# Eight unread products in the last unit of layer 0's attention, and layer 3's feed-forward worked by halves of its hidden width

## The diff under test

In layer 0's attention TensorE makes eight products that nothing reads, of the identity and 256 context columns, in the last unit alone: three ahead of the score's wait, one ahead of the mix's, four ahead of the output product's. They go into a PSUM bank whose last reader is done.

In layer 3's feed-forward the gate and up products, the SiLU, the multiply, the last step of the rounding, the turning and the copy are done in halves of 512 columns. The rounding's last step becomes a plain product with the block scale, which is first written as bfloat16 by one more small operation; the rounding of the stage's input takes the same route. The copy of the very last half goes from ScalarE to VectorE, behind the first tile's addition.

```diff
@@ -356,7 +356,14 @@
                             ins = nc.tensor.transpose(ps_n[:, j, :], normal[:, m % DEPTH, j, :], ident[:])
                         ins.then_inc(g("n_turned"), 1)
+                    def keep_warm(m, count):
+                        if m == UNITS - 1:
+                            for _ in range(count):
+                                mm(ps[:, 0, 0:T], ident[:], CT[:, 0, 0:T], start=True, stop=True)
                     def score(m):
+                        keep_warm(m, 3)
                         pe.wait_ge(g("qk_copied"), m + 1)
                         pe.wait_ge(g("soft_step"), 2 * m)
@@ -374,6 +381,7 @@
                         ins.then_inc(g("p_turned"), 1)
                     def mix(m):
+                        keep_warm(m, 1)
                         pe.wait_ge(g("p_copied"), m + 1)
                         for att in range(2):
                             for b in range(BPT):
@@ -384,6 +392,7 @@
                     def out(m):
                         grp, n = divmod(m, NT)
+                        keep_warm(m, 4)
                         pe.wait_ge(g("cat_made"), m + 1)
                         pe.wait_ge(p_split, (grp + 1) * NT)
                         for c in range(2 * HP):
@@ -573,7 +582,7 @@
 MX_BLOCK = 32
 EXPONENT = 0x7F800000
-MX_LINKS = 7
+MX_LINKS = 8
 MX_W_ROUND, MX_W_LARGEST = ROUND * 2.0 ** -1, 6.0
@@ -594,8 +603,21 @@
 F8_LEAST = 2.0 ** -6
-def mx_round(nc, link, x, eighth, clipped, shared, out, largest):
+def mx_round(nc, link, x, eighth, clipped, shared, least, out, largest):
+    mx_scale(nc, link, x, eighth, clipped, shared, least, largest)
+    return mx_back(nc, clipped, least, out)
+def mx_back(nc, clipped, least, out):
+    split = lambda v: v.rearrange("p (b i) -> p b i", i=MX_BLOCK)
+    blocks = clipped.shape[1] // MX_BLOCK
+    return nc.vector.tensor_tensor(split(out), split(clipped), least[:, 0:blocks].unsqueeze(2).to_broadcast([P, blocks, MX_BLOCK]), ALU.mult)
+def mx_scale(nc, link, x, eighth, clipped, shared, least, largest):
     blocks = x.shape[1] // MX_BLOCK
     split = lambda v: v.rearrange("p (b i) -> p b i", i=MX_BLOCK)
@@ -606,9 +628,9 @@
     link(ts(low.bitcast(I32), low.bitcast(I32), EXPONENT, None, ALU.bitwise_and))
     link(ts(low, low, 0.25, 2.0 ** -126, ALU.mult, ALU.max))
     link(nc.vector.reciprocal(inv, low))
+    link(ts(least[:, 0:blocks], low, 1.0 / F8_LEAST, None, ALU.mult))
     link(stt(out=split(eighth), in0=split(x), scalar=F8_LEAST, in1=wide(inv), op0=ALU.mult, op1=ALU.mult, saturate=False))
     link(ts(clipped, eighth, largest * F8_LEAST, -largest * F8_LEAST, ALU.min, ALU.max))
-    return stt(out=split(out), in0=split(clipped), scalar=1.0 / F8_LEAST, in1=wide(low), op0=ALU.mult, op1=ALU.mult)
@@ -2548,12 +2570,13 @@
     H = a["L3_ffn_w_gate"].shape[0]
     HK = H // P
+    HALF, HKH = H // 2, HK // 2
     X, identb = env.X, env.identb
     upT, downT = env.l3f_up, env.l3f_down
     with Stage(nc, "l3f") as st:
         row_norm = RowNorm(st, "norm")
         xh, shared = st.sb("xh", [P, D]), st.sb("shared", [P, 2, H // MX_BLOCK])
-        eighth, clipped = st.sb("eighth", [P, H], F8), st.sb("clipped", [P, H], BF16)
+        eighth, clipped, least = st.sb("eighth", [P, H], F8), st.sb("clipped", [P, H], BF16), st.sb("least", [P, H // MX_BLOCK], BF16)
         xq = st.sb("xq", [P, DEPTH, D], BF16)
         xT = st.sb("xT", [P, DEPTH, KD, P], BF16)
         act_gate = st.sb("act_gate", [P, H])
@@ -2561,13 +2584,15 @@
         iq = st.sb("iq", [P, H], BF16)
         iT = st.sb("iT", [P, HK, P], BF16)
         ps_gate, ps_up = st.ps("ps_gate", [P, H]), st.ps("ps_up", [P, H])
-        ps_x = st.ps("ps_x", [P, KD, P], BF16)
-        ps_i = st.ps("ps_i", [P, HK, P], BF16)
+        ps_t = st.ps("ps_t", [P, 2, HK, P], BF16)
+        ps_x, ps_i = ps_t[:, :, 0:KD, :], ps_t[:, :, 0:HKH, :]
+        cols = lambda half: slice(half * HALF, (half + 1) * HALF)
+        blocks = lambda half: slice(half * HKH, (half + 1) * HKH)
         ps_y = st.ps("ps_y", [P, NT, 512])[:, :, 0:D]
         names = ("x_step", "i_step", "xq_made", "x_turned", "x_copied", "gate_made", "up_made", "silu_made", "inter_made", "iq_made",
-                 "i_turned", "i_copied", "y_made", "added")
+                 "i_turned", "i_copied", "last_copied", "y_made", "added")
         (x_step, i_step, xq_made, x_turned, x_copied, gate_made, up_made, silu_made, inter_made, iq_made,
-         i_turned, i_copied, y_made, added) = (st.sem(s) for s in names)
+         i_turned, i_copied, last_copied, y_made, added) = (st.sem(s) for s in names)
         X_LINKS = 1 + MX_LINKS - 1
         with st.block(clears=False) as block:
             @block.gpsimd
@@ -2581,21 +2606,24 @@
                 def round_x(n, p):
                     link = Steps(dve, x_step, n * X_LINKS)
                     link(row_norm.apply(nc, dve, xh[:], X, n))
-                    mx_round(nc, link, xh[:], eighth[:, 0:D], clipped[:, 0:D], shared, xq[:, p, :], 7.5).then_inc(xq_made, 1)
+                    mx_round(nc, link, xh[:], eighth[:, 0:D], clipped[:, 0:D], shared, least, xq[:, p, :], 7.5).then_inc(xq_made, 1)
                     assert link.count == X_LINKS
                     dve.wait_ge(xq_made, n + 1)
                 def round_inter(n):
-                    dve.wait_ge(silu_made, n + 1)
-                    dve.wait_ge(up_made, n + 1)
-                    nc.vector.tensor_tensor(inter[:], act_gate[:], ps_up[:], ALU.mult).then_inc(inter_made, 1)
-                    dve.wait_ge(inter_made, n + 1)
-                    if n > 0:
-                        dve.wait_ge(i_turned, n)
+                    for half in range(2):
+                        dve.wait_ge(silu_made, 2 * n + half + 1)
+                        dve.wait_ge(up_made, 2 * n + half + 1)
+                        nc.vector.tensor_tensor(inter[:, cols(half)], act_gate[:, cols(half)], ps_up[:, cols(half)], ALU.mult).then_inc(inter_made, 1)
+                    dve.wait_ge(inter_made, 2 * (n + 1))
                     link = Steps(dve, i_step, n * (MX_LINKS - 1))
-                    mx_round(nc, link, inter[:], eighth[:], clipped[:], shared, iq[:], 7.5).then_inc(iq_made, 1)
+                    mx_scale(nc, link, inter[:], eighth[:], clipped[:], shared, least, 7.5)
                     assert link.count == MX_LINKS - 1
-                    dve.wait_ge(iq_made, n + 1)
+                    for half in range(2):
+                        if n > 0:
+                            dve.wait_ge(i_turned, 2 * (n - 1) + half + 1)
+                        mx_back(nc, clipped[:, cols(half)], least[:, half * HALF // MX_BLOCK:], iq[:, cols(half)]).then_inc(iq_made, 1)
+                    dve.wait_ge(iq_made, 2 * (n + 1))
                 def add(n):
                     dve.wait_ge(y_made, n + 1)
@@ -2607,8 +2635,10 @@
                 for n in range(NT):
                     round_inter(n)
-                for n in range(NT):
-                    add(n)
+                add(0)
+                dve.wait_ge(i_turned, 2 * NT)
+                nc.vector.tensor_copy(iT[:, blocks(1), :], ps_i[:, 1]).then_inc(last_copied, 1)
+                add(1)
             @block.tensor
             def _(pe):
@@ -2617,48 +2647,60 @@
                     if n > 0:
                         pe.wait_ge(x_copied, n)
                     for k in range(KD):
-                        ins = nc.tensor.transpose(ps_x[:, k, :], xq[:, p, k * P:(k + 1) * P], identb[:])
+                        ins = nc.tensor.transpose(ps_x[:, p, k, :], xq[:, p, k * P:(k + 1) * P], identb[:])
                     ins.then_inc(x_turned, 1)
                     pe.wait_ge(x_copied, n + 1)
-                    pe.wait_ge(inter_made, n)
-                    for c in range(2 * H // 512):
-                        ps = (ps_gate if c < H // 512 else ps_up)[:, (c * 512) % H:(c * 512) % H + 512]
-                        for k in range(KD):
-                            ins = nc.tensor.matmul(ps, xT[:, p, k, :], upT[:, k, c * 512:(c + 1) * 512], start=(k == 0), stop=(k == KD - 1))
-                        if c + 1 == H // 512:
-                            ins.then_inc(gate_made, 1)
-                    ins.then_inc(up_made, 1)
+                    for half in range(2):
+                        if n > 0:
+                            pe.wait_ge(inter_made, 2 * (n - 1) + half + 1)
+                        for first, ps, done in ((0, ps_gate, gate_made), (H, ps_up, up_made)):
+                            for k in range(KD):
+                                ins = nc.tensor.matmul(ps[:, cols(half)], xT[:, p, k, :], upT[:, k, first + half * HALF:first + (half + 1) * HALF], start=(k == 0), stop=(k == KD - 1))
+                            ins.then_inc(done, 1)
+                def turn_half(n, half):
+                    pe.wait_ge(iq_made, 2 * n + half + 1)
+                    if n > 0:
+                        pe.wait_ge(i_copied, 2 * (n - 1) + half + 1)
+                    for k in range(HKH):
```

(31 more changed lines are left out.)

## The computation

```python
# layer 0 attention: 8 groups of 2 heads, own keys and context keys, width 128
q = _ln(_fp8_linear_pertensor(ln_out, wq, wq_scale, q_in_scale).reshape(b, s, g, hpg, d), qln_w, qln_b)
k = _ln(_fp8_linear_pertensor(ln_out, wk, wk_scale, k_in_scale).reshape(b, s, g, d), kln_w, kln_b)
...
core = _gqa(q, k, v).reshape(b, s, nh * d)        # softmax(q k / sqrt(d)) v
xout = _gqa(qx, kx, vx).reshape(b, s, nh * d)
catq = _div_clamp_fp8(jnp.concatenate([core, xout], axis=-1), proj_smooth)
return jnp.einsum('bsi,oi->bso', catq, wproj) * (proj_in_scale * proj_w_scale)

# layer 3 feed-forward, hidden width 1024
def _quantize_mx(x, ebits, mfrac, emax_elem, max_norm):   # blocks of 32 share an exponent
    xb = x.reshape(shp[:-1] + (shp[-1] // BLOCK, BLOCK))
    amax = jnp.max(jnp.abs(xb), axis=-1, keepdims=True)
    sexp = jnp.floor(jnp.log2(jnp.where(amax == 0, 1.0, amax))) - emax_elem
    scale = jnp.exp2(jnp.clip(sexp, -SCALE_EMAX, SCALE_EMAX))
    return (_quantize_elem(xb / scale, ebits, mfrac, max_norm) * scale).reshape(shp)
gate, up = _mx_linear(x, w_gate), _mx_linear(x, w_up)
return _mx_linear(jax.nn.silu(gate) * up, w_down)
...
x = x + jnp.tanh(g_ffn[3]) * _L3_ffn_ref(_layernorm(x, axis=-1), ...)
```

## Baseline

| | |
|---|---|
| time, median of 3 | 658.96 us (658.15 to 659.45) |
| the profiled execution's own time | 659.16 us |
| span of its slowest core (core 5) | 657.2 us |
| spans of the eight cores | 645.2 to 657.2 us |
| mean granted TensorE clock, share of full speed | 0.842 to 0.863 |
| busy in the span: TensorE / VectorE / ScalarE | 80% / 71% / 58% |
| core 5, 148 to 152 us and 156 to 160 us: granted clock | 0.50 and 0.52 |
| core 5, 160 to 166 us and 166 to 172 us: granted clock | 0.75 and 1.00 |

### Profiler output for the unedited kernel

The page is one execution under the profiler, slowest core; times in us unless marked ns, Lnnn a source line. Parts: engine busy times, 40 slices in busy tenths (PEclk is TensorE's granted clock), DMA queues, the critical chain, the costliest instruction groups (busy, mean ns, idle before and its releaser), DMA issues. The chain is left out here.

```text
span 657.2 us, 9763 instructions; the slowest of 8 cores (645.2 to 657.2 us)
## 1 busy us (share of the span) xinstructions
PE 528.5 (80%) x3196; PEld 372.3 (57%) x3196; DVE 469.3 (71%) x1172; ACT 384.1 (58%) x866; POOL 51.9 (8%) x80
## 2 busy tenths in 40 slices
PE   0799999977999988999996769867788774599743
PEld 0588888865587867788874358522222222166522
DVE  4588888875398887878854959358888882837465
ACT  6588888872426577754751232368898882425321
POOL 1122222210000000000002300100000000020000
PEclk9999999996999999999997889985555555759976
DMA  8502222301597433433614035109989993100000
GB/s 247 186 1 97 97 97 97 116 0 26 191 282 238 153 97 130 127 97 106 200 35 144 1 138 140 49 9 170 159 160 161 163 150 76 55 0 1 1 0 17
DMA packets 103074, 69.24 MB, mean 105 GB/s; under 512 B 72976, under 2 KB 98672, under 8 KB 101872
## 3 DMA queue, kind: packets, MB, share of 16 engines
q1 hardware_dynamic: 103024, 68.62, 39.9%
HBM read 51.57 MB, written 0.26 MB: 79 GB/s over the span
## 5 line engine op out<-in xcount | busy, mean ns | idle before, releaser
L2136 ACT ACTIVATE l2x_r<-l2x_ps_s,l2x_shift,l2x_q_scale 128x512 int16<-128x512 f32 (+1 forms) x96 | 87.5, 918 | 15.9 <-DVE l2x_shift L2167 14.9
L2151 DVE TENSOR_REDUCE l2x_top<-l2x_ps_s 128x1 f32<-128x512 f32 (+1 forms) x96 | 79.8, 863 | 14.3 <-PE l2x_ps_s L2103 13.7
L2103 PE MATMUL l2x_ps_s<-KT,l2x_QT 64*128 64x512 bf16 x128 | 66.8, 600 | 24.3 <-ACT l2x_r L2136 22.2
L343 PE MATMUL l0x_ps<-l0x_w_buf,KT 128*128 128x256 f32 (+1 forms) x256 | 51.4, 345 | 7.3 <-ACT KT L482 6.5
L1161 PE MATMUL l0f_ps_g<-HT,l0f_up 128*128 128x256 f32 (+1 forms) x188 | 49.7, 386 | 9.3 <-DVE l0f_hid L1205 6.6
L1173 PE MATMUL l0f_ps_y<-l0f_down,l0f_hid 128*128 128x256 f32 (+1 forms) x188 | 49.5, 386 | 1.5 <-DVE l0f_hid L1207 1.5
L1161 PE MATMUL l0f_ps_u<-HT,l0f_up 128*128 128x256 f32 (+1 forms) x188 | 48.2, 379 | 0.0
L343 PEld LDWEIGHTS l0x_ps<-l0x_w_buf,KT 128*128 128x128 f32 x256 | 40.8, 200 | 12.7 <-issue 5.7
L1202 DVE TENSOR_TENSOR l0f_hid<-l0f_hid,l0f_ps_u 128x256 f32<-128x256 f32 (+1 forms) x47 | 19.8, 420 | 36.3 <-ACT l0f_hid L1193 24.6
L1161 PEld LDWEIGHTS l0f_ps_g<-HT,l0f_up 128*128 128x128 f32 (+1 forms) x188 | 34.0, 189 | 19.1 <-issue 9.7
L2103 PEld LDWEIGHTS l2x_ps_s<-KT,l2x_QT 64*128 64x128 bf16 x128 | 10.3, 104 | 58.0 <-ACT l2x_r L2136 54.5
(11 more groups left out here) (463 smaller groups left out, 1179.5 us busy)
## 6 DMA issues: line engine op xcount, KB each, us to landing
l0f_up<-in_l0f_up SPq DMA_DIRECT2D x23, 512.0 KB, 4.3
l0x_w_buf<-in_l_w SPq DMA_DIRECT2D x8, 1024.0 KB, 6.5
l0f_down<-in_l0f_down SPq DMA_DIRECT2D x23, 256.0 KB, 4.5
l0x_p_buf<-in_l_p SPq DMA_DIRECT2D x8, 512.0 KB, 7.4
l3x_wo<-in_l3x_o SPq DMA_DIRECT2D x1, 2048.0 KB, 13.3
CT<-in_ctxT SPq DMA_DIRECT2D x1, 1792.0 KB, 20.7
l0f_stage<-in_L_ffn_w_gate SPq DMA_DIRECT2D x1, 1024.0 KB, 8.9
l1f_up<-in_l1f_upT SPq DMA_DIRECT2D x1, 1024.0 KB, 12.0
```

The source lines that it names most:

```text
L343: ins = mm(ps_ab[:, att, j:j + cnt, :], xs[:, LIN.index(lin), k, tile(m)], w[:, k, s0:s0 + cnt, :], start=(k == 0), stop=(k == KD - 1))
L2103: ins = nc.tensor.matmul(bank_of(bank, width)[:, c:c + L2_BANK], QT[rows, h // PAIR, n * P:(n + 1) * P], KT[rows, h // PAIR, first + c:fir ...
L2136: nc.scalar.activation(r[:, m % TURNS_OUT, first:first + width], bank_of(bank, width), ACT.Exp, scale=q_scale[:, n, h:h + 1], bias=shift[: ...
L2151: nc.vector.tensor_reduce(top[:, m % DEPTH, k:k + 1], bank_of(bank, width), AX.X, ALU.max).then_inc(topped, 1)
```

## On the chip

New time over old: 0.9952, so close to no change.

The changed kernel takes 0.9952 of the time before (interval 0.9933 to 0.9971), which is 3.2 us of the 659.83 us that the kernel before had in the same comparison. The median of the changed kernel is 657.21 us over eight runs, and its profiled execution took 653.96 us. The ratio compares only executions in which no die ran slow at a lower clock; the medians count all eight of each kernel.

A forecast was written before the change was run, and what follows sets the result against it. Each core's serial chain was taken as the bound: TensorE waiting on softmax in layer 0's last unit, VectorE in layer 3's feed-forward. 1.6 + 2.1 = 3.7 us off gave 655.3 us, range 652.8 to 657.8.

The forecast's parts named there:

- The total: Whole kernel: 1.6 + 2.1 = 3.7 us off, to 655.3 us; chance of faster by over 0.2% 0.82.
- Layer 3's feed-forward: VectorE is the path there; work in halves was to give 2.1 us together, from the multiply and the end.
- Layer 0: Last unit of attention: clock held, score gives back 0.84 us, mix and output perhaps as much together; 1.6 us counted.
- They fill only half of each wait: Layer 0, last unit: three unread products in the 1.64 us wait, four in 2.19; the clock may still fall.
- An unread product of 256 columns: Layer 0's attention: estimated at some 0.3 us, as six identity products of 128 columns took 0.87 us.
- the strongest way to a slower kernel: Half-speed unread products delay real ones, broadcast scale stays slow, added steps eat tail's gain: about 660.5 us; slower 0.05.
- tail of 1.5 us: End of layer 3's feed-forward: half the turning, 1.01 us copy and 1.89 us down product hide: about 1.5 us.
- The multiply: Layer 3's feed-forward: only half the multiply is left behind the up product, 0.6 us less.
- becomes two of 0.42: Layer 3's last rounding step of 1.23 us becomes two of 0.42, if they run like the plain bfloat16 product.
- The store behind it: After layer 3's last addition: no term counted; what is won on each core's serial chain should reach the end.
- The small step: Layer 3's rounding: the added scale step takes back some 0.2 us a tile and as much at the input.

## Review

### Why the prediction was right, and which terms were mis-sized

- **The total.** The prediction took 3.7 us off and got 3.2 (ratio 0.9952, 0.9933 to 0.9971). The main cause of the measured gain is TensorE's clock between layer 0's attention and its feed-forward: 2.1 us on the mean of eight cores (32.20 to 30.10 us from the last score to the first gate product), and with the unread products alone the kernel took 0.9972 of the time before. Layer 3's feed-forward became 1.16 us shorter, but the store behind it 0.90 longer, and with the halves in layer 3 alone the kernel took 1.0008 (0.9985 to 1.0032). All else together moved by 0.2 us between the two traces. So the traces show 2.1 + 0.3 us where the prediction counted 1.6 + 2.1, and that the total came so near is in part luck.
- **Layer 0: right in kind, under-sized, and put in the wrong place.** The prediction counted 1.6 us, all of it in the last unit's score, mix and output products. The unit itself gave only 0.7 us (12.85 to 12.16). With the clock held throughout it took 11.78 us, on four cores after, which is 1.7 under core 5 before, whose rows the prediction read, but only 1.1 under the mean before, as more of the unit ran at full speed on other cores; on the other four cores after it took 12.4 to 12.7 us, with some unread products at half speed on each. The larger part, 1.4 us, is behind the unit, which the sum didn't look at: the routing of the next stage starts with value products, and eight of them took 5.1 to 6.6 us before and 3.67 on the five cores after where the clock was held. On the other three they took 5.37; of the 24 cores in the three traces with all eight products it is four. With the four products ahead of the last output product alone, all eight cores took 3.67 us there and the stretch was 30.14 us, against 29.36 to 30.10 in the traces with all eight; with the other four alone it was 31.89, since the next stage then began at half speed (5.8 to 6.7 us). So four products did most of the work of the change in this layer.
- **"They fill only half of each wait" was wrong.** An unread product of 256 columns was taken as 0.3 us, from identity products of 128 columns. It is two rows in the trace and takes 0.47 to 0.49 us at full speed (four take 1.89). They fill most of the waits: 0.33 us of idle is left ahead of the score and 0.46 ahead of the last output product, of 1.64 and 2.19. Where the clock had fallen already they run at half speed and delay the real product: on the slowest core after, the first three took 2.48 us and the score started with no idle before it; on three other cores the last four took 2.5 to 2.8 us, the output product started with no idle, and the unit took 0.7 to 0.9 us more than where the clock was held. So what the prediction named as the strongest way to a slower kernel, unread products that delay the real ones, is real on four of eight cores, though smaller than the gain.
- **Layer 3's feed-forward: the tail nearly right, the rounding mis-sized.** The prediction counted 2.1 us and got 1.16 in the stage. Its tail of 1.5 us, which is half of the copy and of the down product without the turning that it names (half of 1.04 us), nearly held: from the end of the last rounding to the end of the last addition 4.61 us before, 3.21 after. The multiply, counted as 0.6 us, won 0.36. The step that failed is that the last rounding step "becomes two of 0.42". A half took 688 ns, the two together 1.29 us with the block scale read once for 32 columns, no faster than the one piece of 1.23 before. With a plain operand in its place a half took 422 ns and the stage 25.13 us, 2.1 under the kernel before, as forecast, though some 0.2 of that is the rounding of the input, which the plain operand made faster too. So this one term is most of the miss in the stage.
- **The store behind it, which the sum put at nothing.** The prediction took what is won in the last stage to reach the end. In the five kernels with the halves, on all 40 cores, the output landed 2.8 to 3.3 us after its issue; in the two without, on all 16, after 2.1 to 2.2. That took back 0.9 us. In each of the 40 one packet of an instruction queue, 25 in the whole program in place of 24, falls into the store, and in none of the 16. That this packet, and so the length of the program, holds the store up fits all 56 cores, but was not tested.
- **What the Trainium skill says of it.** "VectorE: DVE Perf Modes", section "What auto-detection actually checks", has a product of two tensors run at its faster rate only if every tensor is 16-bit and read with a step of one. The trace agrees: a repeated scale, 16-bit like the others, cost 688 ns where the plain operand cost 422.
- **The small step was sized rightly.** The scale written ahead as bfloat16 takes 0.18 us and some 0.03 of gap for each tile. With the halves' extra starts (three pairs at about 0.07 us) VectorE's chain between the multiply and the last rounding grew by 0.63 us, and ate the 0.36 us that the earlier multiply had won.

### What to carry to other kernels

Look for the wait that stands ahead of the next dense stretch of products, not only for the slow product behind a wait: four unread products there were worth 2.1 us, and the four ahead of them 0.2 to 0.3 by themselves. Put them where the last wait is, and size them from the trace so that they end before the real product is ready, which at the lower clock they didn't here. A step taken apart into halves pays where another engine can start on the first half (1.4 us at this tail), and costs where one engine does both. Follow a gain to the end of the program: of 1.2 us won in the last stage, 0.9 were lost in the store behind it. And before an operation is rewritten for a faster rate, time it with its true operands, a repeated scale included.

### What the runs showed that had not been expected

The clock at a single stage boundary decides more than this change does. From the last score product of layer 2's attention to the norm of layer 3's feed-forward, the 56 cores of the seven traces fall into two groups: 32 took 82.6 to 84.9 us and 24 took 88.0 to 89.7. In the shorter group the granted clock, 38 to 53 us into that stretch, is 0.90 to 1.00, in the longer one 0.56 to 0.58; which core gets which changes from kernel to kernel, and nothing in that stretch was changed. Busy time by stretch, core 3 and then core 1 after (us, busy of PE, PEld, DVE, ACT, POOL, clock, DMA share, GB/s):

```profile
576.00:584.00 8.00, 8.00 (x31) 6.58 (x30) 2.12 (x11) 1.61 (x6) 4.86 (x11) 0.50 0.00 0
```

```profile
576.00:584.00 8.00, 7.83 (x45) 5.81 (x46) 3.71 (x13) 3.52 (x11) 4.87 (x11) 1.00 0.00 0
```

TensorE is busy all or nearly all the time in both, with 31 products at the lower of its two levels and 45 at the higher. The Trainium skill's page "TensorE: Matmul & The Clock Gate", Part 1, has the slow clock as the state at rest, which activity releases. The same stage at two speeds agrees with two such states; what would have released it on core 3 was not tried.

In all seven traces the slowest core is one of the longer group. As the time is that of the slowest core, 5 us hang on it, more than on either half of the change, and the time of a single execution says little about changes of this size. It isn't what hides the gain of layer 3's halves: with them alone the mean span of all eight cores, too, was 651.2 us beside 651.3, for the store took the gain back.
